# One more tile of distance between scores and value products, and four value buffers, in a three-stage audio tower kernel

## The edit

In step t the kernel before transposes the exponentials of tile t-1 and forms the value products of tile t-2. The changed kernel transposes those of tile t-2 and forms the value products of tile t-3. ScalarE's copy of the turned exponentials and VectorE's scaling of the context move with them, the PSUM bank of the value products is chosen by t instead of by the tile, and the value rows have four buffers instead of two, so that their writers wait for value products two groups further back. The last transposes, value products and scaling of a group fall one tile later in the following step. The transposes of the context stay at t = 3.

```diff
-        vb = sb("vb", [P, 2, 2 * T, HP, 2 * VW])
+        vb = sb("vb", [P, 4, 2 * T, HP, 2 * VW])
 # ScalarE: copy of turned exponentials
-                    s, tt = (S2, t - 1) if t else (S3, T - 1)
+                    s, tt = (S2, t - 2) if t > 1 else (S3, t + 2)
 # ScalarE: value rows
-                        need(act, b_pv, T * (g1 - 1))
+                        need(act, b_pv, T * (g1 - 3))
...
-                                ins = nc.scalar.activation(v_to(k1, 0, q, odd), v_from(src, q, odd), ACT.Copy)
+                                ins = nc.scalar.activation(v_to((par - S1) % 4, 0, q, odd), v_from(src, q, odd), ACT.Copy)
 # TensorE: transposes of exponentials
-                    s, tt = (S2, t - 1) if t else (S3, T - 1)
+                    s, tt = (S2, t - 2) if t > 1 else (S3, t + 2)
 # TensorE: value products
-                    s, tt = (S2, t - 2) if t > 1 else (S3, t + 2)
+                    s, tt = (S2, 0) if t == 3 else (S3, t + 1)
...
-                        g, k = u - s, (par - s) % 2
+                        g, k = u - s, (par - s) % 4
...
-                                ins = mm(bank[tt % 2][q * SEQ:(q + 1) * SEQ, hp * 2 * VW:(hp + 1) * 2 * VW],
+                                ins = mm(bank[t % 2][q * SEQ:(q + 1) * SEQ, hp * 2 * VW:(hp + 1) * 2 * VW],
 # VectorE: value rows
-                        need(dve, b_pv, T * (g1 - 1))
+                        need(dve, b_pv, T * (g1 - 3))
...
-                                ins = v_.tensor_copy(v_to(k1, 1, q, odd), v_from(src, q, odd))
+                                ins = v_.tensor_copy(v_to((par - S1) % 4, 1, q, odd), v_from(src, q, odd))
 # VectorE: scaling of the context
-                    s, tt = (S2, t - 2) if t > 1 else (S3, t + 2)
-                    cp = bank[tt % 2][:, 0:PV_END].rearrange("p (a b c) -> p a b c", a=HP, b=2)
+                    s, tt = (S2, 0) if t == 3 else (S3, t + 1)
+                    cp = bank[t % 2][:, 0:PV_END].rearrange("p (a b c) -> p a b c", a=HP, b=2)
```

## The computation

```python
h = gelu(layernorm(x).reshape(128, 64, 512) @ W + b)            # tokens

xn = _layernorm(h)                                              # attention, 8 heads of 16
q, k, v = xn @ Wq.T, xn @ Wk.T, heads(xn @ Wv.T)
scores = einsum('bld,hd,bsd->bhls', q, mixing, k)               # mixing: one vector of 128 per head
scores = (scores + (xn @ Wb.T)[heads on keys]) / 4.0
probs  = softmax(scores, axis=-1)
h = h + einsum('bhls,bhsd->bhld', probs, v) @ Wd.T + bd

h = h + gate * expert_of_token(_layernorm(h))                   # 6 experts, 128 -> 512 -> 128, one per token
```

## Where the time went without the edit

| What | Value |
|---|---|
| time, median of 3 (lowest to highest) | 565.12 us (564.69 to 565.22) |
| the profiled execution's own time, and its span | 564.0 us, 562.2 us |
| busy share of the span: PE, PE weight load, DVE, ACT, POOL | 87%, 66%, 71%, 63%, 65% |
| window 315 to 345 us (attention): PE, DVE, ACT, POOL busy | 26.87, 25.11, 19.21, 23.47 us |
| window 225 to 390 us: PE's transposes (L868) waiting for the exponential (L644) | 7.0 us in 10 waits, longest 0.8 us |
| window 225 to 390 us: PE's scores (L840) waiting for the mixed keys (L1230) | 5.6 us in 7 waits, longest 2.6 us |
| clearing of the value buffers on POOL (L388) at the start | 1.91 us, from 0.71 us on; POOL's next wait ends at 8.84 us |

### One profiled run, no edit

One profiled execution on the slowest core, in us unless ns is written; L12 is line 12 of the kernel. 1 busy time (PEld: TensorE's weight loads), 2 busy tenths in 40 slices (PEclk: granted clock), 3 DMA queues, 4 the chain that ended last, 5 costly groups with the idle time before them and its releaser, 6 DMA issues.

```text
span 562.2 us, 15528 instructions
## 1 busy us (share of the span) xinstructions
PE 488.4 (87%) x4183; PEld 373.1 (66%) x4184; DVE 400.5 (71%) x1400; ACT 356.3 (63%) x777; POOL 364.7 (65%) x606
## 2 busy tenths in 40 slices
PE   2779999987899999988997889987869999999992
PEld 1679899963445555545554455554559999999991
DVE  6867888724689888889887888889866555555550
ACT  1669999976777676677664767665456455454450
POOL 5747878824444477877776777777576765565662
PEclk9989999997999999999999999999999999999997
DMA  8547666800000000000000000000556322222220
GB/s 318 152 114 178 173 174 187 234 1 1 2 0 3 1 18 14 17 16 21 22 11 11 20 19 15 14 21 11 130 173 184 105 72 67 68 71 61 69 62 6
DMA packets 32636, 39.91 MB, mean 71 GB/s; under 512 B 5296, under 2 KB 19250, under 8 KB 32578
## 3 DMA queue, kind: packets, MB, share of 16 engines
q1 hardware_dynamic: 27648, 30.43, 19.7%
q0 software_dynamic: 4256, 8.53, 4.5%
q10 hardware_dynamic: 674, 0.27, 0.2%
HBM read 29.88 MB, written 9.66 MB: 70 GB/s over the span
## 4 chain that ended last, share of the span: by engine, by line
PE 56%; DVE 19%; issue 10%; ACT 6%; POOL 5%; DMA 1%; SPq 0%; DVEq 0%; POOLq 0%; ACTq 0%
PE bank L807 11%; PE bank L795 11%; PE bank L720 6%; PE bank L840 5%; DVE xs L1230 3%; PE bank L733 3%; POOL rs L416 3%; DVE mx L1259 3%; PE bank L857 3%; PE bank L911 3%; PE bank L898 3%; PE bank L868 3%; PE bank L912 2%; PE bank L822 2%; PE bank L783 2%
## 5 line engine op out<-in xcount | busy, mean ns | idle before, releaser
L436 POOL DMA_INDIRECT rows<-row,pos x64 | 67.6, 1056 | 28.9 <-issue 22.9
L534 POOL DMA_INDIRECT out<-eo_b,er_b x53 | 56.9, 1074 | 41.6 <-DVE eo_b L1201 25.0
L840 PE MATMUL bank<-xs,qt 128*64 128x512 f32 x256 | 70.5, 630 | 6.0 <-DVE xs L1230 5.6
L807 PE MATMUL bank<-w_sb,xs 128*128 x552 | 73.3, 276 | 2.7 <-DVE xn_area L1201 2.3
L720 PE MATMUL bank<-tok_area 128*128 128x128 f32 x512 | 70.5, 282 | 0.0
L1259 DVE TENSOR_REDUCE mx<-bank 128x8 f32<-128x512 f32 x64 | 43.9, 686 | 36.0 <-PE bank L843 32.9
L807 PEld LDWEIGHTS bank<-w_sb,xs 128*128 128x128 f32 x552 | 67.2, 192 | 3.4 <-issue 3.2
L720 PEld LDWEIGHTS bank<-tok_area 128*128 128x128 f32 x512 | 65.3, 196 | 1.5
L644 ACT ACTIVATE pe_<-pr 128x512 f32<-128x512 f32 x64 | 40.1, 627 | 41.0 <-DVE pr L1264 40.7
L636 ACT ACTIVATE pt<-bank 128x512 f32<-128x512 f32 x64 | 38.0, 594 | 43.6 <-PE bank L868 43.3
L1007 DVE BATCH_NORM_STATS2 st<-xs 128x6 f32<-128x128 f32 x256 | 55.0, 278 | 14.6 <-POOL nm L418 9.8
(11 more groups left out here) (192 smaller groups left out, 1047.9 us busy)
## 6 DMA issues: line engine op xcount, KB each, us to landing
xs<-in_x SPq DMA_DIRECT2D x64, 256.0 KB, 2.8
tok_out<-in_w SPq DMA_DIRECT2D x16, 256.0 KB, 2.8
er_b<-rows SPq DMA_DIRECT2D x53, 66.0 KB
w_sb<-in_w SPq DMA_DIRECT2D x12, 256.0 KB, 5.3
tok_area<-rows SPq DMA_DIRECT2D x16, 66.0 KB, 2.3
rows<-row,pos POOLq DMA_INDIRECT x64, 2.5
out<-eo_b,er_b POOLq DMA_INDIRECT x53, 2.4
rows<-pad SPq DMA_DIRECT2D x12, 66.0 KB
```

Source lines behind the costliest of these rows:

```text
L436: nc.gpsimd.indirect_dma_start(out=rows[:, :], out_offset=bass.IndirectOffsetOnAxis(ap=pos[:, k, t:t + 1], axis=0), in_=row[:, k, t, 0:ROW ...
L534: nc.gpsimd.indirect_dma_start(out=out, out_offset=bass.IndirectOffsetOnAxis(ap=r[:, TOKEN:TOKEN + 1].bitcast(I32), axis=0), in_=o, in_off ...
L807: ins = mm(dst[:, 0:D], hidt[:, on.k(3), c, :], w2_sb[:, bass.ds(e2, 1), c, :], start=(c == 0), stop=(c == HC - 1))
L840: mm(sc[s * SEQ:(s + 1) * SEQ, :], qt[:, k, c:c + SEQ], kmix[:, k, :, c:c + SEQ], start=True, stop=False, skip_group_check=True)
```

## Measured

Change in run time: +0.35%.

| | before | changed |
|---|---|---|
| time, median (lowest to highest) | 564.9 us (563.35 to 565.79, 8 runs) | 566.55 us (565.3 to 567.72, 8 runs) |
| ratio to before, 95% interval | | 1.0035 (1.0021 to 1.0050) |
| the profiled execution, its span, its mean granted clock of TensorE | 564.0 us, 562.2 us, 0.981 | 567.05 us, 565.1 us, 0.973 |
| granted clock in all 8 timed runs | | 0.970 to 0.973 |

The account below looks back on a forecast made before the run. The prediction took a loop over TensorE, ScalarE, GpSimd and VectorE to set the 17.45 us group period. Steady groups summed to 0 us and the drain lost 0.2 to 1 us, partly made good: 565.3 us, range 563.4 to 567.0 us.

Parts of the forecast that it names:

- the side that had been given 0.27: Whole kernel: the outcome that the change makes it slower, chance 0.27, against 0.23 faster and 0.50 within 0.2%.
- the slower end of the range: Whole kernel: the drain exposes both leftover tiles and the later context transposes in full, some 0.1 us lost per group.
- The loop that sets the period: Steady groups: TensorE's value projection, ScalarE's copy, GpSimd's bias operand and VectorE's last mixed key set 17.45 us a group.
- The 0.73 us wait for the exponential: TensorE, third tile of a step: removed, 0.73 us a group, but gains nothing, becoming a longer wait for the mixed key.
- VectorE's earlier start: VectorE in the steady groups: would bring a gain only by shortening its collisions with GpSimd; chance of faster 0.23.
- Sum for the steady groups: 0 us: Attention groups: the removed waits and the later context scaling all lie off the period's loop, so together 0 us.
- The late scaling of the context: End of each group: last scaling comes a tile later, just ahead of the context transposes, costing about 0.3 us inside slack.
- The drain: Steps behind the last scores: two tiles left instead of one, last value product later; 0.2 to 1 us lost, partly recovered.
- The value buffers: Ahead of VectorE's value rows: four buffers remove a wait of at most 0.19 us, off the loop, so no gain.
- The large clearing at the start: GpSimd at the start: clearing twice the value buffers adds some 1.9 us, where it idles for over 5 us.

## Afterwards

### Why the prediction was right in its number and wrong on the steady groups

The forecast was no measurable change, 565.3 us with a range of 563.4 to 567.0 us; measured was 566.55 us, inside the range, but slower by 0.35% (interval 0.21% to 0.50%), on the side that had been given 0.27. That it lies inside is in part luck: the slower end of the range was thought of as a costly drain and some 0.1 us a group, and the loss came from TensorE's clock, which the forecast didn't mention.

**Main cause.** TensorE's clock. With one more tile between scores and value products, the granted clock in the profiled execution fell to 1.2 GHz in two groups of the attention loop in which the kernel before kept 2.4 GHz, and these two groups took 21.17 instead of 19.59 us and 19.09 instead of 17.45 us. When TensorE's waits ahead of the context transposes and ahead of the first scores were filled with throw-away transposes from the loop on, the mean granted clock rose from 0.972 to 0.980, the two groups took 19.43 and 17.42 us, and the whole kernel took 564.53 us, ratio 1.0003 (0.9986 to 1.0021) to the kernel before, though it did more work. Filling of this kind made the kernel before 0.22% slower (0.08% to 0.37%), at a mean clock of 0.977 against 0.978. That a low clock makes these groups long is shown; what in the new order of the work makes the clock fall is not.

**The loop that sets the period: right.** The forecast said that the value projection, ScalarE's copy, GpSimd's bias operand and VectorE's last mixed key set the group's 17.45 us, and that none of the removed waits lies on it. Steady groups at full clock took 17.39 to 17.51 us after the change. The 0.73 us wait for the exponential went, and the wait for the mixed key grew from 0.52 to 0.85 us. VectorE's earlier start bought nothing: its mixed key took 1.60 us instead of 1.20 us and ended 0.29 us behind GpSimd's operation both times; earlier in the step, with no GpSimd operation running when it starts, one such operation takes 0.48 us. The Trainium skill, "SBUF — State Buffer", section "Who interferes with whom", says that VectorE operations of this kind can share a port pair with GpSimd, and that then the one issued second blocks until the first finishes. The trace agrees: VectorE started 0.99 and 0.59 us behind GpSimd's operation and ended 0.29 us behind its end both times.

**The step that failed: "Sum for the steady groups: 0 us".** It counted waits off the loop as free, and took every group to run at the clock of the one that had been read. The late scaling of the context was put at about 0.3 us "inside the same slack"; it was measured as a wait of 0.73 us on TensorE, and it did stay inside the slack. What the sum had no term for is the clock: behind such waits two groups ran partly at 1.2 GHz, on the loop, and took 1.58 and 1.64 us longer. Two groups of that are 3.2 us, more than the 2 us that the kernel lost. That these waits are the reason isn't shown beyond this: with both filled, the two low stretches were gone.

**The early groups: a gain that the forecast missed.** In the last two steps ahead of the loop, which are written out and run faster, the groups took 16.82 and 16.95 us, and 16.54 and 16.64 us after the change: 0.3 us gained in each. Between 179 and 229 us TensorE's listed waits fell from 3.7 us, 1.4 of them for the exponential, to 2.3 us, all for the scaled context. That the removed wait for the exponential is what gained it was not tried by itself. It hides part of the loss.

**The drain: not shown to cost anything.** The forecast put 0.2 to 1 us on the steps behind the last group's scores, in which that group's products come later. From the last group's first scores to the end the profiled execution took 174.06 us, 1.63 us longer than before, but it holds two more low stretches of the clock than before (from 411.5 and 421.5 us on), and with these products moved back to their old place that part took 173.95 us and the kernel 566.79 us. The two filled forms of the changed kernel differ only in the early steps and have the later products both; with one low stretch this part took 172.73 us, with two (from 398 and 408 us on) 174.61 us, and the kernel before with one 172.43 us. So most of the 1.63 us can be the clock; how much it is stays open, as where a stretch lies may matter as well.

**The value buffers: right.** The large clearing at the start took 3.73 instead of 1.91 us, and GpSimd's wait behind it ended at 8.29 us, against 8.84 us before: it cost nothing. At 34 us the changed kernel was 0.22 us ahead. At 42 us it was 1.55 us ahead, as the kernel before had a low stretch of the clock at 35.5 us in this execution and the changed one hadn't; apart from the clearing, no edit of the change touches that stage. The four buffers were not tried alone.

### What to carry to other kernels

Moving a wait off TensorE's order only helps if the loop that sets the period holds that wait; follow the loop through all engines before taking a wait for the bound. A wait that is off the loop may still not be free on TensorE: look at the granted clock of each stretch, and compare groups of the same work with and without a drop of the clock, before putting a difference of half a per cent down to the order of the work. Filling a wait with throw-away products tests that cheaply, but it has to be left out where there is no slack, and the kernel before needs the same kind of filling as a control, whose clock has to be looked at too: here the control had a low stretch of its own, and its group took 21.03 us.

### What the runs showed of the hardware

The clock fell at the same places of the program in two executions, of the changed kernel (305.5, 336.5, 391, 411.5, 421.5 us) and of the one with the drain caught up (306.5, 337, 392, 412.5, 422.5 us), so a drop isn't mere chance. Nor is it fixed by the program: the kernel before ran at mean clocks of 0.972 to 0.982. And a wait alone doesn't foretell it. The wait behind the turn of the loop (its jump back to the start), 1.98 us in both kernels, was followed by a drop in the changed kernel and by none in the kernel before (first before, then changed):

```profile
307.00 1.15 PE L857 MATMUL bank<-w_att_sb,ctxt 128*128 128x134 f32 x8 [1.98 <-ACT kt L652]
305.27 1.61 PE L857 MATMUL bank<-w_att_sb,ctxt 128*128 128x134 f32 x8 [1.98 <-ACT kt L652]
```

The groups that begin at 262.70 and 280.20 us had the waits of the one at 336.35 us ahead of them (0.72 or 0.73, and 0.85 or 0.86 us) and no drop. The sum of the waits doesn't foretell it either: between 245 and 375 us TensorE's listed waits add up to 15.0 us before and 15.6 us after the change, and to 7.4 us in the kernel before filled from the loop on, which had a drop. What in TensorE's idle time decides it was not isolated; the filling worked on both waits at once. The Trainium skill, "TensorE: Matmul & The Clock Gate", section "A second HAM failure mode: psum-queue depth-cycling", tells of a kernel whose short idle times between groups of products made the clock swing between its two levels. This trace agrees as to kind: the two levels showed here in a loop with waits of 0.73 and 0.85 us a group.

The mean clock of a run isn't its time. Over 29 runs the kernel before took 563.4 us on average in the 10 runs at 0.981 and 565.0 us in the 12 runs at 0.978, 1.6 us for the lower clock. But the changed kernel took 565.4 us in the 3 runs at 0.970 and 567.0 us in the 4 runs at 0.973. That a drop costs less, or nothing, where TensorE waits for others would fit, but no kept trace shows where the low stretches of the runs at 0.970 lay.
